# Recurrence projections in three fp16 products, and a re-ordered delta-rule pass with 8-head rounds

### What does this kernel compute?

```
# first layer, the recurrence (A, B, Ca, Cb, D are five 256x256 projections)
xn = x * (rms_w / sqrt(mean(x**2) + eps))
a = sigmoid(xn @ A.T + A_b);  b = xn @ B.T
c = silu(xn @ Ca.T) * (xn @ Cb.T);  d = sigmoid(xn @ D.T)
h[t] = a[t] * h[t-1] + d[t] * b[t]
out = (c * h) @ out_w.T + out_b + x

# third layer, for each batch and head (state S is 128x128)
q, k, v = silu(short_conv(x @ Wq)), ... ;  g = -exp(A_log) * softplus(x @ Wfa @ Wfb + dt_bias)
S = S * exp(g[t])
u = (v[t] - k[t] @ S) * beta[t]
S = S + outer(k[t], u);  o[t] = q[t] @ S
out = (rmsnorm(o) * sigmoid(gate)) @ Wo
```

### What was edited?

In the recurrence the five projections are made of three fp16 products (high part by high part, and the two mixed ones) instead of one fp32 product; ScalarE and VectorE split the weights and the turned input into high and low parts. In the delta stage the zero fills of buffers are waited for later, TensorE's loop body holds 8 heads (32 passes), `pair(0)` of the next pass stands in level 5, `turn_v` of the next pass ahead of level 6 and `turn_kq` inside it, `begin_mt` is one instruction of VectorE instead of four of ScalarE, and ScalarE's `spread_aq` and `spread_mt` are moved ahead.

```diff
+F16 = mybir.dt.float16
...
+WS = 256.0
+PARTS = ((0, 0), (0, 1), (1, 0))
...
+        if more is not None:
+            more()
...
+        if self.split:
+            for k in range(KC):
+                src, hi = self.banks[2 * (g % 2) + k][:, :], self.xT[:, 0, k, g * 512:(g + 1) * 512]
+                if kc == 0:
+                    e.activation(hi, src, ACT.Identity).then_inc(self.kept[0], 1)
+                else:
+                    eng.wait_ge(self.kept[0], KC * g + k + 1)
+                    e.tensor_tensor(self.xT[:, 1, k, g * 512:(g + 1) * 512], src, hi,
+                                    ALU.subtract).then_inc(self.kept[1], 1)
+            return
...
+                if r == 0:
+                    pe.wait_ge(w_hi, KC)
+                    pe.wait_ge(w_lo, KC)
...
-                        mm = nc.tensor.matmul(pj[p][:, :], wi[:, kc, p, c * P:(c + 1) * P],
-                                              xT[:, kc, b * L:(b + 1) * L], start=kc == 0, stop=kc == KC - 1)
+                        for i, (pw, px) in enumerate(PARTS):
+                            mm = nc.tensor.matmul(pj[p][:, :], wf[:, pw, kc, p, c * P:(c + 1) * P],
+                                                  xs[:, px, kc, b * L:(b + 1) * L],
+                                                  start=kc == 0 and i == 0, stop=kc == KC - 1 and i == 2)
                     mm.then_inc(projected, 1)
...
             act.wait_ge(loaded, 64)
+            act.wait_ge(w_scale, 1)
+            for kc in range(KC):
+                nc.scalar.activation(wf[:, 0, kc, :, :], wi[:, kc, :, :], ACT.Identity,
+                                     scale=vws[:, kc:kc + 1]).then_inc(w_hi, 1)
             nin.scalar(act)
...
+            v.tensor_scalar(vws[:, :], vec[:, 0, :], WS, None, ALU.mult).then_inc(w_scale, 1)
+
+            def split_w():
+                dve.wait_ge(w_scale, 1)
+                for kc in range(KC):
+                    dve.wait_ge(w_hi, kc + 1)
+                    v.scalar_tensor_tensor(out=wf[:, 1, kc, :, :], in0=wi[:, kc, :, :], scalar=vws[:, kc:kc + 1],
+                                           in1=wf[:, 0, kc, :, :], op0=ALU.mult, op1=ALU.subtract).then_inc(w_lo, 1)
+
+            nin.vector(dve, split_w)
...
-                v.tensor_tensor(u[:, q, :], pj[2][:, :], sig[:, q, 1, :], ALU.mult).then_inc(gated, 1)
+                v.scalar_tensor_tensor(out=u[:, q, :], in0=pj[2][:, :], scalar=1.0 / WS, in1=sig[:, q, 1, :],
+                                       op0=ALU.mult, op1=ALU.mult).then_inc(gated, 1)
...
-        CREDIT = {"DVE": ((grownT, 7), (masked, 14), (acc_made, 4)), "ACT": ((v_kept, 1), (mt_spread, 2))}
+        CREDIT = {"DVE": ((grownT, 7), (masked, 14), (acc_made, 4)), "ACT": ((v_kept, 1), (mt_spread, 2), (aq_spread, 2))}
         ZEROED = 12
         block = ctx.enter_context(nc.Block())
...
             def level_zt(j, n, p):
                 pe.wait_ge(y_kept, 7 * n + j + 1)
+                if j == 0:
+                    pe.wait_ge(grownT, 7 * n + 7)
                 pe.sem_inc(tiles_begun, 1)
                 for i in range(TB):
                     if j < HL:
...
-                    pe.wait_ge(acc_made, 4 * n + 4)
+                    pe.wait_ge(acc_made, 4 * n + 2)
                 mmul(pU, MT[:, q, i, :], Rb[:, :] if i else Vt[:, q, 0, :], start=True, stop=True).then_inc(u_mm, 1)
...
                     pe.wait_ge(aq_spread, 2 * n + 2)
+                    pe.wait_ge(acc_made, 4 * n + 4)
                 mmul(pO[:, t], U[:, i % 2, :], AqT[:, q, i, :], start=i == 0, stop=True).then_inc(o_mm, 1)
...
-            pe.wait_ge(zeroed, ZEROED)
             pe.wait_ge(w_hi, 3)
             pe.wait_ge(w_lo, 1)
             for s in (3, 0, 1, 2, 4):
                 project(s, 0, 0)
+            pe.wait_ge(zeroed, ZEROED)
             grams(0, 0)
             turn_v(0)
             pair(0, 0, 0)
-            with pe.Fori(0, H // 2) as pair_of_heads:
-                for hb in range(2 * B):
-                    h, b = pair_of_heads * 2 + hb // B, hb % B
+            with pe.Fori(0, 2) as half_of_heads:
+                for hb in range(H // 2 * B):
+                    h, b = half_of_heads * (H // 2) + hb // B, hb % B
                     n, n1, b1, p, q = h * B + b, h * B + b + 1, (b + 1) % B, b % 2, (b + 1) % 2
                     level_y(0, n, p)
                     pair(1, n, p)
                     pair(6, n, p)
                     grams(n1, q)
                     level_zt(5, n, p)
+                    pair(0, n1, q)
                     out_mm(1, n, b, h)
+                    turn_v(n1)
                     level_y(6, n, p)
-                    pair(0, n1, q)
+                    turn_kq(n, p)
                     level_zt(6, n, p)
-                    turn_v(n1)
-                    turn_kq(n, p)
             n = H * B
             for i in range(TB):
                 if i:
...
+            def begin_mt(n, p):
+                dve.wait_ge(stat_v, 4 * n + 4)
+                v.tensor_tensor(MTs[:, p, :, :], eye[:, :].unsqueeze(1).to_broadcast([P, TB, HALF]),
+                                st[:, p, 4, :].unsqueeze(2).to_broadcast([P, TB, HALF]), ALU.mult).then_inc(mt_begun, 1)
+
...
-            v.memset(ones[:, :], 1.0).then_inc(zeroed, 1)
-            v.memset(pa[:, :], 0.0).then_inc(zeroed, 1)
             for s, c in CREDIT["DVE"]:
                 dve.sem_inc(s, c)
             dve.wait_ge(consts, 64)
-            dve.wait_ge(zeroed, ZEROED)
             split_w(0)
+            v.memset(ones[:, :], 1.0).then_inc(zeroed, 1)
+            v.memset(pa[:, :], 0.0).then_inc(zeroed, 1)
             dve.wait_ge(w_hi, 3)
             for s in range(3):
                 for k in range(1, TAPS):
...
             mask_aq(0, 0, 0)
+            dve.wait_ge(zeroed, ZEROED)
             with dve.Fori(0, H) as h:
                 for b in range(B):
                     n, n1, b1, p, q = h * B + b, h * B + b + 1, (b + 1) % B, b % 2, (b + 1) % 2
...
                     mask_a(0, n1)
+                    mask_aq(0, n1, q)
                     collect(0, n, b)
                     growT(6, n, p)
-                    mask_aq(0, n1, q)
                     if b1 == B - 1:
                         dve.wait_ge(proj[4], n1 + 1)
                         split_w(h + 1)
...
-            def begin_mt(n, p):
-                act.wait_ge(stat_v, 4 * n + 4)
-                for i in range(TB):
-                    k = s_.activation(MTs[:, p, i, :], eye[:, :], ACT.Identity, scale=st[:, p, 4, i:i + 1])
-                k.then_inc(mt_begun, 1)
-
...
             def spread_aq(n, p):
-                act.wait_ge(masked, 14 * n + 14)
+                act.wait_ge(masked, 14 * n + 14 + 12)
                 s_.activation(AqT[0:HALF, p, :, 0:HALF], AqS[0:HALF, p, :, :], ACT.Identity).then_inc(aq_spread, 1)
                 s_.activation(AqT[HALF:P, p, :, HALF:P], AqS[HALF:P, p, :, :], ACT.Identity).then_inc(aq_spread, 1)
...
                 act.sem_inc(s, c)
-            act.wait_ge(zeroed, ZEROED)
             split_w(0)
             act.wait_ge(w_hi, 3)
             s_.preload_act_table_set("natural_log_exp_and_others")
...
             roots(0, 0)
             keep_v(0, 0)
+            act.wait_ge(zeroed, ZEROED)
             with act.Fori(0, H) as h:
                 for b in range(B):
                     n, n1, b1, p, q = h * B + b, h * B + b + 1, (b + 1) % B, b % 2, (b + 1) % 2
                     h1 = h + 1 if b == B - 1 else h
                     keep_y(0, n)
                     keep_kq(n)
-                    spread_aq(n, q)
                     keep_u(0, n)
                     if b1 == 0:
                         act.wait_ge(w_hi, 3 * h + 6)
                     tanh_gate(n1, q)
                     keep_y(5, n)
+                    spread_aq(n, p)
                     silu(2, n1, q)
                     if b1 == B - 1:
                         split_w(h + 1)
                     s_.preload_act_table_set("natural_log_exp_and_others")
                     norm(n)
+                    spread_mt(n, p)
                     keep_y(6, n)
-                    begin_mt(n1, q)
-                    spread_mt(n, p)
                     roots(n1, q)
                     keep_v(n1, q)
             n = H * B
             keep_kq(n)
-            spread_aq(n, 1)
             for i in range(TB):
                 keep_u(i, n)
             square_out(n)
                                 ALU.mult).then_inc(scaled, 1)
-            for t in (Vt[:, 1, :, :], AqS[:, 1, :, :], MT[:, :, :, :], AqT[:, :, :, :], kqP[:, 1, :, :], kQt[:, :, :], sg[:, 1, :],
+            for t in (Vt[:, 1, :, :], AqS[:, :, :, :], MT[:, :, :, :], AqT[:, :, :, :], kqP[:, 1, :, :], kQt[:, :, :], sg[:, 1, :],
                       dec[:, 1, :], wo[:, :]):
                 g.memset(t, 0.0).then_inc(zeroed, 1)
```

(51 more changed lines are left out.)

### Where does the old version spend its time?

One profiled execution on the slowest core, in us unless ns is written; L12 is line 12 of the kernel. 1 busy time (PEld: TensorE's weight loads), 2 busy tenths in 40 slices (PEclk: granted clock), 3 DMA queues, 4 the chain that ended last, 5 costly groups with the idle time before them and its releaser, 6 DMA issues. The chain is left out here.

```text
span 2632.6 us, 96668 instructions
## 1 busy us (share of the span) xinstructions
PE 2303.6 (88%) x38361; PEld 1727.5 (66%) x38362; DVE 1663.4 (63%) x4410; ACT 1413.5 (54%) x3266; POOL 1166.6 (44%) x1478
## 2 busy tenths in 40 slices
PE   4959895899899989999998999899989989996696
PEld 2435573677677777777777777677767777774364
DVE  4573454676667767676766677667767666765512
ACT  1142104666666656665666566566656656664312
POOL 0002003565555655565655566555656555652100
PEclk9979896899999989999999999999999999997798
DMA  1057800000000000000000000000000000000100
GB/s 59 1 181 208 249 13 26 4 11 5 12 5 11 5 11 12 6 11 5 11 5 11 5 11 5 14 11 5 11 5 11 5 12 5 11 4 1 49 1 32
DMA packets 23885, 69.73 MB, mean 26 GB/s; under 512 B 6849, under 2 KB 16290, under 8 KB 19490
## 3 DMA queue, kind: packets, MB, share of 16 engines
q1 hardware_dynamic: 22690, 60.89, 7.7%
q0 software_dynamic: 768, 2.62, 0.4%
HBM read 58.78 MB, written 4.72 MB: 24 GB/s over the span
## 5 line engine op out<-in xcount | busy, mean ns | idle before, releaser
L1860 POOL TENSOR_TENSOR da_kqP<-da_kqP,da_dec 128x512 f32<-128x512 f32 x449 | 529.8, 1180 | 666.5 <-PE bank L1250 559.2
L1432 DVE SCALAR_TENSOR_TENSOR da_y<-bank,da_hc,da_y 128x511 f32<-128x511 f32 (+2 forms) x585 | 433.5, 741 | 12.0 <-ACT da_y L1654 5.0
L1205 PE MATMUL bank<-da_xs,da_w 128*128 128x512 f16 x1170 | 326.1, 389 | 0.0
L1285 PE MATMUL bank<-da_MTs,da_Yf 64*64 64x32 f32 x6144 | 256.5, 222 | 75.6 <-ACT da_Yf L1707 61.6
L1481 DVE TENSOR_TENSOR da_AT<-bank,da_mask 128x128 f32<-128x128 f32 x385 | 112.1, 291 | 332.8 <-PE bank L1250 308.1
L1863 POOL TENSOR_TENSOR da_kQ<-da_kQ,da_dec 128x256 f32<-128x256 f32 x449 | 305.4, 680 | 0.0
L1285 PEld LDWEIGHTS bank<-da_MTs,da_Yf 64*64 64x64 f32 x6144 | 221.4, 136 | 105.8 <-issue 96.3
L1707 ACT ACTIVATE da_Yf<-bank 128x128 f32<-128x128 f32 x384 | 107.6, 280 | 260.7 <-PE bank L1272 260.7
L1736 ACT ACTIVATE da_U<-bank 128x128 f32<-128x128 f32 x260 | 72.1, 277 | 293.8 <-PE bank L1312 290.2
L1272 PEld LDWEIGHTS bank<-da_M,da_AT 64*64 64x64 f32 x5120 | 178.1, 137 | 78.6 <-issue 55.5
L1272 PE MATMUL bank<-da_M,da_AT 64*64 64x32 f32 x5120 | 213.6, 224 | 0.0
(11 more groups left out here) (300 smaller groups left out, 4800.8 us busy)
## 6 DMA issues: line engine op xcount, KB each, us to landing
ex_wgu<-in_ex_wgu SPq DMA_DIRECT2D x16, 1408.0 KB
ex_wd<-in_ex_wd SPq DMA_DIRECT2D x16, 704.0 KB
da_w_raw<-in_da_w SPq DMA_DIRECT2D x17, 512.0 KB, 3.4
da_wo_raw<-in_da_wo SPq DMA_DIRECT2D x17, 128.0 KB, 2.3
x<-in_x SPq DMA_DIRECT2D x1, 2048.0 KB, 8.2
ex_tab<-ex_xh SPq DMA_DIRECT2D x1, 2048.0 KB, 11.2
ff_w_raw<-in_ff_w SPq DMA_DIRECT2D x1, 2048.0 KB, 9.9
out_x<-x SPq DMA_DIRECT2D x1, 2048.0 KB, 7.5
```

The lines of the kernel that those rows point to most:

```text
L1205: mm = mmul(out, w[:, pw, r, :], src[:, px, c, b * L:(b + 1) * L], start=i == 0 and (s >= 3 or c == 0), stop=i == 2 and (s >= 3 or c == KC ...
L1285: mm = mmul(dense(pZT[c:c + HALF, i * Q:(i + 1) * Q], j), Yf[c:c + HALF, j, i, :], right(MTs[c:c + HALF, p, i, :], j), start=True, stop=True)
L1432: v.scalar_tensor_tensor(out=y[:, s, k:L], in0=pj[s][:, 0:L - k], scalar=hc[:, s * TAPS + 3 - k:s * TAPS + 4 - k], in1=y[:, s, k:L], op0=A ...
L1860: g.tensor_tensor(r, r, f[:, :, 0].unsqueeze(1).unsqueeze(3).to_broadcast([P, 2, nb, w_]), ALU.mult).then_inc(scaled, 1)
```

### How long did it take before?

| what | value |
|---|---|
| time, median of 3 runs | 2634.87 us (2628.53 to 2636.18) |
| profiled execution | 2634.51 us, span 2632.6 us |
| granted TensorE clock, mean | 0.942 of full speed |
| TensorE matmul busy | 2303.6 us (88%) |
| VectorE busy | 1663.4 us (63%) |
| ScalarE busy | 1413.5 us (54%) |
| GpSimd busy | 1166.6 us (44%) |
| one fp16 product of 512 columns (128x512, delta stage), mean | 389 ns |
| recurrence stage | from the start to about 130 us |
| delta stage: 64 passes | from about 448 us to about 2450 us |

### What did the forecast say?

The prediction took TensorE, busy for 88% of the span, to bound the kernel in both changed stages. Its terms summed to 15 + 5 + 27 + 42 = 89 us less, 2546 us, range 2515 to 2588.

### Faster or slower?

Change in run time: -3.9%.

The kernel took 2527.89 us (median of 4 runs, 2525.08 to 2533.45) beside 2631.7 us for the kernel before in the same comparison: ratio 0.961, 95% interval 0.9581 to 0.9638, or 104 us less.

What follows compares the result with a forecast made beforehand.

Steps and rivals of the forecast that it cites:

- Recurrence: First stage: 240 fp16 products take about 52 us instead of 72.1, splitting adds about 5 us; net 15 us less.
- Zero fills of buffers at the delta stage's start: Delta stage start: zero fills hold back the first weight split; about 5 of TensorE's 11.3 us wait go.
- Loop turns: Delta stage: TensorE's seven loop turns cost 31 us in all; one is left, 27 us less.
- The step that priced a turn by its idle time alone: Delta stage loop: each turn of TensorE costs about 2.8 us plus 1.7 us of issue.
- Joints of the passes: Delta stage, between passes: TensorE's 61.6 us wait for the copy of Yf mostly goes; net 0.65 us a pass, 42 us.
- an issue gap: Ahead of level 6 in each pass: moved pair 0 and the turn of V fill this gap; no separate size.
- The reason given for the joints: At the joint, ScalarE loses four instructions beginning MT, 1.06 us, two spreads move; V is done before level 0's copy is wanted.
- priced the instruction at 0.4 us: Delta stage: VectorE gains 0.4 us of work before it frees level 6's bank, taking back some of the joints' gain.
- VectorE's late release of level 6's bank: Level 0 waits for it; with earlier-awaited pair 0 and V's turn, might cost 96 us: about 2684 us; chance of slower 0.03.

### Why was the prediction right in sum, and where its steps missed?

The forecast was 89 us less, 2546 us; measured were 104 us less, 2528 us, inside the range of 2515 to 2588. The main cause of the outcome is that TensorE idles less in the 64 passes of the delta stage, at the joint between two passes and at the turns of its loop, and then also spends less time at half clock. The passes took 94.4 us less: TensorE's idle time in them fell from 141.5 to 79.8 us, and its busy time by 32.7 us, with 132 us at half clock before and 65 after. The forecast had 69 us of idle time for the two (27 for the turns, 42 for the joints) and nothing for the clock. Both idle terms came out a little smaller than forecast, and the clock, a term that was left out, more than made up for it; that the sum came so near is in part luck.

- **Recurrence, 15 us forecast.** Right: its end came 13.8 us earlier. 80 fp32 products (72.1 us) became 240 fp16 ones (53.8 us, forecast 52), and the first began 4.0 us later for the splitting of weights and input (forecast 5). With the fp32 recurrence put back into the new kernel the stage ended 12.3 us later and the whole took 17 us more, give or take 14. The experts' stage behind it took 7 us longer in the traced run, but it varied between 276 and 287 us over eight traces without any change in its code.
- **Zero fills of buffers at the delta stage's start, waited for later, 5 us forecast.** Right by the trace: the wait ahead of the first projection fell from 11.3 to 5.9 us. No run had this part alone.
- **Loop turns, 27 us forecast.** The direction was right, and so was the idle time: with 8 heads alone in the loop body of the kernel before, TensorE idled for 24.5 us less in the passes; with 2 heads put back into the kernel after, for 22.2 us more. The step that priced a turn by its idle time alone (2.8 plus 1.7 us) left out that behind a turn TensorE works for some microseconds at a granted clock of 0.50. In these two pairs of traces the busy time moved by another 27.9 and 12.1 us. 8 heads alone made the kernel before 41 us faster, 2 heads put back made the kernel after 27 us slower, each to about 15 us.
- **Joints of the passes, 42 us forecast.** The idle time is nearly what was forecast: the 8-head kernel before and the kernel after differ by 37.1 us of TensorE's idle time in the passes, the kernels with 2 heads by 39.5. The whole passes differ by 41.9 and 60.0 us, the rest being busy time, of which the clock explains only a part; by the passes that neither a turn nor a fall of the clock lengthened, the joints gave some 53 us, 0.83 us a pass where 0.65 was forecast. The wait for ScalarE's copy at level 0 (called Yf) fell by 39.6 us. The small gaps at level 6 and before pair 1 went too: the wait for ScalarE's copy of level 6, which the forecast had called an issue gap, from 14.7 to 3.1 us, and that for GpSimd's scaling from 12.4 to 5.4.
- **The reason given for the joints, that ScalarE loses the 1.06 us in which it begins MT (it writes the scaled identity from which the next pass's inversion starts).** Half right. It is needed: with MT begun by ScalarE again the new kernel took 86 us more; in its trace the passes had 34 us more idle time and 55 us more busy time, with 171 us at half clock instead of 65. It does nothing by itself: with MT begun by VectorE alone, the kernel before became 28 us slower. The instruction took 1.63 us at the median instead of 0.42, as it fell together with GpSimd's scaling of pair 0 (the first products of the next pass's keys and queries). TensorE then waited 44.1 us in all for VectorE's mask where it had waited for Yf (61.6 us before, 7.3 now); its idle time in the passes rose by 10.1 us, its busy time by 19.4 us, with 166 us at half clock instead of 132. The forecast priced the instruction at 0.4 us without asking what GpSimd does at that moment. In the full change TensorE makes pair 0 in level 5, and in most passes GpSimd is done with it when VectorE begins MT. With TensorE's old order put back the instruction took 1.75 us again, and the kernel 23 us more, give or take 14. That VectorE's mask now stands ahead of its sums, and that ScalarE's spreads were moved, was not tried alone, so what these give is not shown.
- **VectorE's late release of level 6's bank.** It was seen rightly as a cost: TensorE waited for it 42 times, 10.5 us in all.

The single parts do not add up (86 us for one taken back, 23 for the other, some 53 for both with all the rest). Each needs the other to be of use: VectorE's instruction alone made the kernel before 28 us slower, and the whole change without it was 25 us slower, give or take 16, than the kernel before with 8 heads alone.

### What carries over to other kernels?

At a joint between iterations, follow all engines' lists across it, not only the one whose wait is named: taking 1 us off ScalarE's list moved the wait to VectorE and won nothing until the order on TensorE let GpSimd and VectorE out of each other's way. Before you move an instruction to VectorE, look at what GpSimd runs at that moment. Where TensorE's idle gaps recur, count the granted clock behind them as well as the gap. Here the gaps gave 62 us and the clock 33; the gaps could be forecast from the waits, and the clock's part varied from trace to trace (12 and 28 us for the same six turns).

### What did the runs show of the hardware that was not expected?

- An instruction of VectorE with two inputs in SBUF, 128x256 fp32, took 0.42 us when GpSimd was idle and 1.75 us when it started 0.02 us behind one of GpSimd's; it ended 0.28 us behind that one. In three traces (VectorE's instruction alone in the kernel before, the kernel after with TensorE's old order, the kernel after) all 138 long executions of it started at most 0.31 us behind one of GpSimd's and ended 0.28 us behind it. The ten that overlapped GpSimd and yet took 0.42 us had all started first, by 0.03 us or more. Even in the kernel after, the product of 128x4 elements in VectorE's statistics took 0.43 us where the kernel before needed 0.16 us in the mean, and it ended 0.02 us behind GpSimd's. In the kernel before, at 1017.99 us, a VectorE product with one input in PSUM took its usual 0.29 us though it started 0.02 us behind GpSimd's scaling of 1.52 us. The Trainium skill, SBUF — State Buffer, section "SBUF: two separate sides", says that VectorE and GpSimd share one pair of ports as an exclusive lock: an instruction of VectorE with two SBUF inputs and one of GpSimd that reads SBUF do not run together, and the later one waits for the whole of the other. The traces agree, in every kernel where the two met.
- TensorE's granted clock went to 0.50 behind a loop turn's idle 2.4 us, and in the kernel before also from 980 to 986.6 us, when the full clock had been back for 17 us. The Trainium skill, TensorE: Matmul & The Clock Gate, section "What's actually happening", says that the clock is set by how busy TensorE has been lately. The first fall agrees with that. Ahead of the second TensorE had been busy for 4.00 us of 4.00 from 974 us on and then idle for 0.28 us between 979 and 980; what set it off was not tried. Such falls lengthened 12 of the 49 passes away from the turns by over 1 us before and 10 of 49 after, so they are in both kernels alike.
